# Node roots and setup roots on ScalarE, sums by wide identity products, and the gate's tanh beside the softmax

### What does this kernel compute?

```python
h = relu(layernorm(x)); x = x + attention0(h) + h @ Wres.T     # dot-product softmax over each node's edges, 8 heads
h = relu(layernorm(x)); x = x + segment_sum((h @ W)[src] * (edge_attr @ edge_w), dst) + b
h = relu(layernorm(x)); h = ln1(h)                             # third layer
att = elu(segment_softmax_sum(h @ W_attn))                     # 8 heads
pm = segment_max(relu(h @ W_pool + b_pool)[src])               # 0 where a node has no edge
gate = sigmoid((h @ W_gself + pm @ W_gneigh + b_gate) @ W_gr + b_gr)
h2 = ln2((att * gate) @ W_hr + b_hr + h)
x = x + elu(h2 @ W_si + b_si) + h2
h = relu(layernorm(x)); x = x + relu(gcn_conv(h))              # scales by deg ** -0.5 at both ends
```

### Which lines change?

Setup: the weights' and bias parts' transfers are issued by ScalarE's queue and the edges' by SyncE's alone, targets first and awaited apart from sources; the split of the biases comes after the edge counts on VectorE; the power with exponent -0.5 on GpSimd is replaced by Ln, Exp and Square on ScalarE and a Newton step on VectorE. First layer's sums: x2 = residual + x0 is summed in PSUM by two identity products of 512 columns and copied out by ScalarE, where VectorE added the two. Second layer: the edge groups' roots go to ScalarE and VectorE in the same way, and the node blocks' gain product (128x1024) moves from VectorE to GpSimd. In the node blocks of the second and third layer x2 enters the sum by two identity products of 512 columns in place of eight transposing products of 128; so it does, with one in place of four, in the third layer's last stage. Third layer's first pass: the node roots go to ScalarE and VectorE, and the gate's tanh is left out of it; the softmax stage loads all logits as 128x1568, takes the tanh and stores them. ScalarE's function table is loaded at the start of the stages. The `AT` tables, and so the order of the steps, are new in the first layer's sums, the second layer and both stages of the third; one is shown.

```diff
-                sp.wait_ge(spread, 16 * 12)
...
+
+            @block.scalar
+            def _(act):
+                with nc.allow_non_contiguous_dma(reason="a few columns of weights' length"):
+                    for dst, src in loads:
+                        act.dma_start(dst, src).then_inc(loaded, 16)
+                act.preload_act_table_set("natural_log_exp_and_others")
+                act.wait_ge(parts_ready, 1)
+                for k, dst in enumerate((bias3, biassi, biashr, bias1)):
+                    for j in range(3):
+                        act.dma_start(dst[j:j + 1, :], part[:, k, j, :]).then_inc(spread, 16)
+                act.wait_ge(count_ready, 1)
+                act.activation(count_log[:, :], count[:, :], ACT.Ln).then_inc(guessed, 1)
+                act.wait_ge(guessed, 1)
+                act.activation(guess[:, :], count_log[:, :], ACT.Exp, scale=-0.5).then_inc(guessed, 1)
+                act.wait_ge(guessed, 2)
+                act.activation(guess2[:, :], guess[:, :], ACT.Square).then_inc(guessed, 1)
+                act.wait_ge(spread, 16 * 12)
...
-                g.memset(halfl[:, :], -0.5).then_inc(pool_ok, 1)
...
-                g.wait_ge(count_ready, 1)
-                g.tensor_tensor(tabs[:, 3, :], count[:, :], halfl[:, :], ALU.pow).then_inc(dinv_ready, 1)
...
-                ch.mark(v.tensor_copy(left[:, 0, :], rows[:, 0, :]))
-                ch.mark(v.tensor_copy(left[:, 2:4, :], rows[:, 2:4, :]))
-                ch.link(v.tensor_scalar(left[:, 1, :], rows[:, 1, :], 1.0, None, ALU.add))
-                for j in range(3):
...
                 ch.mark(v.scalar_tensor_tensor(out=tabs[:, 2, :], in0=more[:, :], scalar=BIG, in1=val[:, 0, :],
                                                op0=ALU.mult, op1=ALU.add))
-                ch.mark(v.tensor_copy(tabs[:, 0, :], val[:, 3, :]))
+                v.wait_ge(src_in, 16 * len(source_list))
+                ch.mark(v.tensor_copy(tabs[:, 0, :], ints[:, 3, :]))
...
                 v.sem_inc(count_ready, 1)
 
+                ch.mark(v.tensor_copy(left[:, 0, :], rows[:, 0, :]))
+                ch.mark(v.tensor_copy(left[:, 2:4, :], rows[:, 2:4, :]))
...
+                v.sem_inc(parts_ready, 1)
+
+                v.wait_ge(guessed, 3)
+                ch.link(v.scalar_tensor_tensor(out=guess2[:, :], in0=guess2[:, :], scalar=-0.5, in1=count[:, :],
+                                               op0=ALU.mult, op1=ALU.mult))
+                v.scalar_tensor_tensor(out=tabs[:, 3, :], in0=guess2[:, :], scalar=1.5, in1=guess[:, :], op0=ALU.add,
+                                       op1=ALU.mult).then_inc(dinv_ready, 1)
...
@@ -729,6 +749,14 @@
                     "N_RELU0": relu_t,
                     "N_NORM2": lambda i, h: normalise(i, h, 1, self.n2, self.u),
                 }
+                if self.sum_on_pe:
+                    def copy_x2(i, h):
+                        act.wait_ge(self.mm_ready, i * U + h + 1)
+                        wait(act, self.x2_stored[h], 16 * i)
+                        wait(act, self.var_ready[1], (i - 1) * U + h + 1)
+                        act.activation(flat(self.x2[h]), bk(0, 2), ACT.Identity).then_inc(self.x2_ready, 1)
+
+                    steps["N_X2"] = copy_x2
...
                         ins = pe.matmul(btile(t // 4, t % 4), self.hT0[0][:, t, :], wres0[:, :], start=False,
-                                        stop=t % 4 == 3)
+                                        stop=t % 4 == 3 and not self.sum_on_pe)
+                    if self.sum_on_pe:
+                        for b in range(2):
+                            ins = pe.matmul(bk(b), ident[:, :], flat(self.x0[h])[:, 512 * b:512 * b + 512], start=False,
+                                            stop=True)
                     ins.then_inc(self.mm_ready, 1)
...
-                return {"O_NORMH": lambda i, h: normalise(i, h, 0, self.nh, self.u), "O_YT": y_t, "O_EXPZ": exp_z,
...
+                if self.roots_on_act:
+                    for k, n in ((0, "O_GUESSH"), (1, "O_GUESS3")):
+                        steps[n] = lambda i, h, k=k: rough_root(
+                            act, self.root_link[k], i * U + h + 1, self.small[k][h], self.var_ready[k], self.guessed[k])
+                return steps
...
-                    inverse_root(g, self.root_link[k], at, sm, W, self.var_ready[k], self.rstd_ready[k])
+                    if not self.roots_on_act:
+                        inverse_root(g, self.root_link[k], at, sm, W, self.var_ready[k], self.rstd_ready[k])
...
@@ -986,11 +1028,12 @@
                     pe.wait_ge(self.yT_ready, at)
                     pe.wait_ge(self.x_loaded[h], 16 * (i + 1))
                     wait(pe, self.x3_ready, at - 1)
+                    for b in range(2):
+                        pe.matmul(bk(self.by + b), ident[:, :], flat(self.x2[h])[:, 512 * b:512 * b + 512], start=True,
+                                  stop=False)
                     for t in range(W):
-                        pe.matmul(btile(self.by + t // 4, t % 4), self.hTh[h % 2][:, t, :], ident[:, :], start=True,
-                                  stop=False)
-                        ins = pe.matmul(btile(self.by + t // 4, t % 4), ident[:, :], self.x2[h][:, t, :], start=False,
-                                        stop=True)
+                        ins = pe.matmul(btile(self.by + t // 4, t % 4), self.hTh[h % 2][:, t, :], ident[:, :],
+                                        start=False, stop=t % 4 == 3)
                     ins.then_inc(self.y_ready, 1)
...
+                if self.roots_on_act:
+                    for k, n in ((0, "O_REFINEH"), (1, "O_REFINE3")):
+                        steps[n] = lambda i, h, k=k: refine_root(
+                            v, self.newton_link[k], i * U + h + 1, self.small[k][h], self.guessed[k],
+                            self.rstd_ready[k])
...
+                    if gates:
+                        by_eighth = gate_d.rearrange("k e -> (k e)").rearrange("(p l) -> p l", p=P)
+                        sp.dma_start(gate[:, :], by_eighth).then_inc(gate_loaded, 16)
+                        sp.wait_ge(gate_ready, 1)
+                        sp.dma_start(by_eighth, gate[:, :]).then_inc(gate_put, 16)
...
+                    if gates:
+                        act.wait_ge(gate_loaded, 16)
+                        act.activation(gate[:, :], gate[:, :], ACT.Tanh).then_inc(gate_ready, 1)
                     act.wait_ge(ab_ready, 1)
                     act.activation(new[:, :], new[:, :], ACT.Exp)
                     act.activation(keep[:, :], keep[:, :], ACT.Exp).then_inc(exp_ready, 1)
...
-            norms = NodeNorms("l0m", phase, ctx, groups, nodes - groups, False)
+            norms = NodeNorms("l0m", phase, ctx, groups, nodes - groups, False, True)
...
-            AT = dict(LOAD=0.760, LOADX=3.267, AGG=1.753, RES=0.766, BACK=0.985, X1=4.943, ST=5.710, N_LOAD=0.059,
-                      N_STATS0=0.000, N_GUESS0=0.000, N_REFINE0=0.816, N_NORM0=1.108, N_TURN0=0.199, N_RELU0=1.775,
-                      N_RES0=0.604, N_X2=3.137, N_ST1=3.815, N_STATS2=3.275, N_GUESS2=3.260, N_REFINE2=4.193,
-                      N_NORM2=4.456, N_ST2=6.096)
+            AT = dict(LOAD=0.694, LOADX=0.124, AGG=0.715, RES=3.085, BACK=3.654, X1=2.687, ST=4.280, N_LOAD=0.445,
+                      N_STATS0=0.623, N_GUESS0=0.541, N_REFINE0=1.442, N_NORM0=1.009, N_TURN0=3.421, N_RELU0=1.645,
+                      N_RES0=3.742, N_X2=2.105, N_ST1=5.072, N_STATS2=3.447, N_GUESS2=3.309, N_REFINE2=4.244,
+                      N_NORM2=4.748, N_ST2=5.704)
...
-            outs = NodeOuts("l1n", phase, ctx, 0, groups, (0, 2, 4), False)
+            outs = NodeOuts("l1n", phase, ctx, 0, groups, (0, 2, 4), True)
...
-                    "ROOT": lambda i, h: inverse_root(g, root_link, i * U + h + 1, small[h], EW, var_ready, rstd_ready),
-                    "ROOT2": lambda i, h: inverse_root(g, root2_link, i * U + h + 1, small2[h], EW, var2_ready,
-                                                     rstd2_ready),
                 } | outs.gpsimd(g))
...
+                act.preload_act_table_set("natural_log_exp_and_others")
...
+                                            "X2": form_x2, "NORMS2": norms2, "REFINE": lambda i, h: refine_root(
+                                                v, newton_link, i * U + h + 1, small[h], guessed, rstd_ready),
+                                            "REFINE2": lambda i, h: refine_root(
+                                                v, newton2_link, i * U + h + 1, small2[h], guessed2, rstd2_ready)} | outs.vector(v))
...
-            outs = NodeOuts("l2n", phase, ctx, groups, nodes - groups, (0, 2, 4), False, 2)
+            outs = NodeOuts("l2n", phase, ctx, groups, nodes - groups, (0, 2, 4), False, 2, True)
...
+                def gate_logit(i, h):
                     at = i * U + h + 1
                     act.wait_ge(gate_ready, at)
```

(84 more changed lines are left out.)

62 lines of the change are left out of this document (30 added, 32 removed).

### Where does the old version spend its time?

One profiled execution on the slowest core, in us unless ns is written; L12 is line 12 of the kernel. 1 busy time (PEld: TensorE's weight loads), 2 busy tenths in 40 slices (PEclk: granted clock), 3 DMA queues, 4 the chain that ended last, 5 costly groups with the idle time before them and its releaser, 6 DMA issues. The chain is left out here.

```text
span 4303.5 us, 64746 instructions
## 1 busy us (share of the span) xinstructions
PE 2995.2 (70%) x17243; PEld 2209.5 (51%) x17243; DVE 3077.6 (72%) x7282; ACT 2511.4 (58%) x5597; POOL 2805.7 (65%) x2808
## 2 busy tenths in 40 slices
PE   0777773365666588888888699999992778643333
PEld 0444441244555466666666466666661667533332
DVE  2899996788999688888888466666665777643333
ACT  0788984366666576676676476777761677510000
POOL 3777772577774466666666688888870333377777
PEclk9999997677777789889889899999995899855555
DMA  1677775688777455555555466666653778643332
GB/s 61 202 245 243 246 242 159 181 227 237 255 259 248 145 182 190 176 179 189 178 177 170 155 203 207 200 202 207 201 193 101 238 247 250 207 126 118 118 113 84
DMA packets 588190, 813.53 MB, mean 189 GB/s; under 512 B 94679, under 2 KB 375368, under 8 KB 588040
## 3 DMA queue, kind: packets, MB, share of 16 engines
q1 hardware_dynamic: 531624, 723.54, 51.7%
q0 software_dynamic: 56448, 88.63, 7.9%
HBM read 459.67 MB, written 355.45 MB: 189 GB/s over the span
## 5 line engine op out<-in xcount | busy, mean ns | idle before, releaser
L553 POOL DMA_INDIRECT l_xin<-t_n,l_index x588 | 661.4, 1125 | 197.3 <-issue 165.5
L553 POOL DMA_INDIRECT l_xin<-in_x_dram,l_index x392 | 449.9, 1148 | 141.6 <-issue 121.3
L553 POOL DMA_INDIRECT l_xin<-t_x,l_index x196 | 230.3, 1175 | 206.8 <-DVE l_index L546 144.0
L509 POOL TENSOR_TENSOR l2b_small<-l2b_small,half 128x4 f32<-128x4 f32 x98 | 116.5, 1189 | 337.6 <-DVE l2b_small L2071 337.6
L2173 ACT ACTIVATE l_hT<-ps 128x1024 f32<-128x1024 f32 x49 | 50.2, 1024 | 484.3 <-PE ps L2188 484.3
L1416 POOL DMA_INDIRECT row_map<-edge_row,scat_i x196 | 205.0, 1046 | 170.0 <-POOLq L81 106.7
L1421 POOL DMA_INDIRECT smap_i<-row_map,src_i x196 | 232.1, 1184 | 72.3 <-issue 65.6
L559 POOL DMA_INDIRECT out_dram<-l_res,l_index x196 | 205.2, 1047 | 65.3 <-issue 56.1
L2194 PE MATMUL ps<-w,l_total 128*128 128x128 f32 x392 | 101.7, 441 | 162.5 <-DVE l_total L2216 162.5
L2187 PE MATMUL ps<-ident,l_xin 128*128 128x128 f32 x196 | 84.6, 432 | 185.7 <-DMA l_xin<-t_n,l_index 185.7
L2212 DVE TENSOR_TENSOR_SCAN l_agg<-l_same,l_agg,l_hT 128x512 f32<-128x512 f32 x48 | 61.6, 1284 | 195.0 <-ACT l_hT L2173 195.0
(11 more groups left out here) (365 smaller groups left out, 10970.6 us busy)
## 6 DMA issues: line engine op xcount, KB each, us to landing
l0n_x<-in_x_dram SPq DMA_DIRECT2D x49, 512.0 KB, 4.9
hd_e<-l_hT SPq DMA_DIRECT2D x98, 256.0 KB, 2.1
t_x<-l0n_x SPq DMA_DIRECT2D x49, 512.0 KB, 5.5
t_n<-l0n_n SPq DMA_DIRECT2D x49, 512.0 KB
l0m_x<-in_x_dram SPq DMA_DIRECT2D x49, 512.0 KB, 7.5
t_x<-l0m_x SPq DMA_DIRECT2D x49, 512.0 KB, 6.9
t_n<-l0m_n SPq DMA_DIRECT2D x49, 512.0 KB
l1n_n<-t_n SPq DMA_DIRECT2D x49, 512.0 KB, 5.9
```

What stands on the lines that cost most here:

```text
L509: g.tensor_tensor(sm[:, RSTD, t], sm[:, VAR, t], half[:, t], ALU.pow).then_inc(link, 1)
L553: g.indirect_dma_start(out=dst[:, w, :], out_offset=None, in_=table, in_offset=bass.IndirectOffsetOnAxis(ap=index[:, w:w + 1], axis=0), bo ...
```

### What were the times without the change?

| stage | us | PE | DVE | ACT | POOL | granted clock | DMA share |
|---|---|---|---|---|---|---|---|
| setup, 0 to 99 | 99 | 5.86 | 20.30 | 0.00 | 34.71 | 1.00 | 0.16 |
| third layer's softmax, 3250 to 3314 | 64 | 2.72 | 40.42 | 3.00 | 0.00 | 0.50 | 0.19 |
| third layer's sums and output, 3314 to 3728 | 414 | 320.18 | 303.66 | 279.75 | 146.64 | 0.88 | 0.79 |
| whole span | 4303.5 | 2995.2 | 3077.6 | 2511.4 | 2805.7 | 0.83 | |

### Faster or slower?

The kernel needs nearly the same time, 0.28% more.

The changed kernel takes 4320.17 us, the median of 20 runs, against 4307.86 us for the kernel before, also of 20: a ratio of 1.0028, 95% interval 1.0015 to 1.0042. It is slower by 12 us, or 0.3%, where 172 us were to be saved. The profiled execution took 4316.3 us, its span is 4314.6 us.

A forecast was written before the change was run, and what follows sets the result against it. It took TensorE to bound the third layer's first pass, and waits between engines the second layer. Savings of 45 + 40 + 50 + 30 + 7 = 172 us off 4304.88 gave about 4133 us, range 4045 to 4215 in 8 cases of 10.

The forecast's parts named there:

- I take 40 us off: Third layer's first pass: TensorE, busy 834.11 of 854 us, sheds 51 us, other engines stay under its 783; 40 us saved.
- in-order queues wait on each other: Second and third layers: new orders hold TensorE up 5 us a group in each, giving about 4620 us; slower 0.04.
- the root chains on ScalarE and the gain product on GpSimd: Second and third layers: the steps named as holding TensorE up by 5 us a group if the kernel ended slower.
- 51 us leave TensorE: Third layer's first pass: two 512-column identity products a block, about 100 us, replace sixteen small matmul instructions costing 151.6 us.
- Setup, 45 us off: Setup: GpSimd's 31.74 us power replaced in about 3 us on ScalarE and VectorE, transfers and bias parts moved; 45 us saved.
- First layer's sums, 30 us off: First layer's second pass: a 59.7 us sum leaves VectorE, busy 576.84 of 637 us, but DMA share is 0.78; 30 us saved.
- Second layer, 50 us off: Second layer: product saves TensorE 51 us, roots leave GpSimd, which gets the gain; waits rule, new order decides; 50 us saved.
- Third layer's last stages, 7 us off, tanh hidden: Third layer's end: final part limited by loads, about 7 us saved; tanh beside softmax adds under 2 us, behind VectorE's scans.

### Why was the prediction wrong?

The main cause is the order of the third layer's first pass. That pass took 1000.8 us in place of 867.2 and ate all that the other stages gave. In SyncE's new order the store of the last normed rows stands ahead of the next loads; SyncE waits there until ScalarE and GpSimd have normed them, the load of the node rows leaves late, VectorE's gain product waits for it, the index copy waits behind the product, GpSimd's gathers wait for the copy, and TensorE waited for the gathers in 23 of 49 groups, 68.7 us in all. After such waits its granted clock fell (0.57 in the 8 us behind a wait of 2.88 us), which cost 63 us more of busy time. It took both, the late load and the copy behind the product. With this one store taken one block later the stage took 885.1 us and the kernel 0.978 of the time before; with SyncE's steps alone back in their old order, 865.6 us; with the index copy and the gathers one turn earlier, while the product still waited for its load, 877.9 us and 0.973; with the old order on all engines, 865.5 us and 0.970 of the time before.

- *"I take 40 us off" in the third layer's first pass.* This is the step that failed, in two ways. First, the prediction compared the engines' busy sums (TensorE 783 after the saving, all others under it) and took for granted that TensorE would stay packed in an order that was new on every engine. It named the danger, that in-order queues wait on each other, only as a far tail, with a chance of 0.04 for a slower kernel, and with the wrong carriers: the root chains on ScalarE and the gain product on GpSimd. With the roots put back on GpSimd the kernel grew to 4401.19 us, so they were no part of the loss; the gain product is on GpSimd in the second layer alone, and that layer got 30.4 us shorter. The second way is the size of the saving, told next.
- *"51 us leave TensorE" by the wide products.* This term was mis-sized. The prediction took the busy time of the old small products, 151.6 us, for their cost. But the rows of two interleaved lines (151.6 and 156.6 us) count shared time twice: a block's sum took 3.76 us before and 3.70 us with wide products. A product of 512 columns moves as many columns as four of 128. The wide products alone gave 8 us in this pass, none in the second layer and 0.9976 of the time. With the old order and the rest of the change the pass gained 2 us, not 40. The Trainium skill, "Perfetto Trace Analysis", section "Identifying the Most-Contended Engine", says that matmul busy time is not a good measure of how close TensorE is to its peak, because pipelined instructions look smaller in the trace. Here the error goes the other way: the two rows add up to 308 us for 184 us of time (49 times 3.76).
- *Setup, 45 us off.* Right: 42.3. The power on GpSimd (31.74 us) was replaced by three ScalarE steps of 0.37 us each and two VectorE steps of 0.36 us, 1.96 us from the first start to the last end: 29.8 us. The step began 9.3 us earlier (43.16 for 52.41), and what follows it took 3.3 us less.
- *First layer's sums, 30 us off.* The way was right, the size too small: 59.9. VectorE's busy time fell from 578 to 523 us, as the add of 59.7 us left it, and the stage fell by about as much. The DMA share of 0.78 was taken for a limit; it rose to 0.86, at 265 GB/s. The order is new in this stage too, and how much of the gain is the order's was not tried.
- *Second layer, 50 us off.* It gave 30.4. The product's saving was not there (964.7 us with it alone). The rest, roots to ScalarE, gain product to GpSimd (2.40 us each there, 1.22 on VectorE) and the new order, gave the 30 us together; which of them did was not tried.
- *Third layer's last stages, 7 us off, tanh hidden.* They took 10.4 us more. The tanh is as forecast: the softmax stage went from 57.6 to 58.6 us. The sums and output went the other way, from 440.6 to 450.0 us, in an order that is new there as well. It is not a chance of one trace: the two stages together took 504.5 to 515.9 us in the other five traces with the new code there, and 498.2 and 492.6 us in the two with the old. The cause was not tried.

With the old order in that one pass the kernel took 4174.92 us, inside the range that was forecast (4045 to 4215). That is in part luck: the terms that fell short, by 38 us in this pass, 20 in the second layer and 17 in the third layer's last stages, were in part made good by the first layer's sums, which gave 30 us more than was counted on.

### What carries over to other kernels?

A new order of steps is a change of its own: before counting on an engine to stay packed, which hangs on the others being in time, ask of each in-order queue what it now waits for ahead of what, down to the queue that only issues transfers. Here a load stood behind a store of the newest result, and an index copy that feeds gathers stood behind a step that waits for that load; taking away either one made the stage 116 to 135 us shorter. Price a matmul by start-to-start time in the timeline, not by the busy time of its row, above all where two lines alternate.

### What did the runs show of the hardware?

In float32, a product with 512 moving columns gave no more per column than four with 128: 1.82 us for four instructions of 512 columns and 3.76 us for 32 of 128, 0.89 ns and 0.92 ns a column, at a granted clock of 1.00. After a single wait of 2.88 us in an otherwise packed TensorE the clock was 0.57 over the next 8 us, and work of 2.05 us took 3.78. The length of the wait alone does not decide it: in the kernel after the clock fell behind a wait of 2.16 us and not behind one of 2.46, and with the roots on GpSimd it stayed at 1.00 behind one of 3.33 us. A gather of 128 rows landed 2.3 us after GpSimd began it when it was the first of its group, and 6.1 us after (the median of 23) when it was the last and SyncE's transfers ran beside it; in the group shown above the DMA share was 0.95 from 2757.5 to 2763.0 us. GpSimd took 31.74 us for a power over 128x196 elements, where ScalarE's logarithm, exponential and square took 0.37 us each. A multiply of 128x1024 took GpSimd 2.40 us and VectorE 1.22 us.
